# Product and residual between maximum and subtraction in VectorE's attention step

## The diff under test

On VectorE, in each step of the second stage, the subtraction of the maximum moves from ahead of the product and the residual to behind them. Its waits move with it, and so do the waits of the product and residual relative to it. The maximum, the reciprocal and the small operations stay where they were, and no instruction is added or dropped. The programs of the other engines are the same.

```diff
                     nc.vector.reciprocal(RD[:, g % 2, :], bank(5)[:, P * (g % 2):P * (g % 2) + P]).then_inc(rd_done, 1)
-                if n < NT:
-                    dve.wait_ge(mx_done, n + 1)
-                    need(dve, pt_done, 2 * (n - 2))
-                    nc.vector.tensor_tensor(SB[:, n % 3].rearrange("p (h k) -> p h k", h=H), sc,
-                                            MX[:, n % 2, :].unsqueeze(2).to_broadcast([P, H, SEQ]), ALU.subtract).then_inc(sub_done, 1)
...
                 m = n - L_X1
                 if 0 <= m < NT:
                     nc.vector.tensor_tensor(X[:, m, 0:D], bank(7)[:, P:2 * P], X[:, m, 0:D], ALU.add).then_inc(x1_done, 1)
+                if n < NT:
+                    dve.wait_ge(mx_done, n + 1)
+                    need(dve, pt_done, 2 * (n - 2))
+                    nc.vector.tensor_tensor(SB[:, n % 3].rearrange("p (h k) -> p h k", h=H), sc,
+                                            MX[:, n % 2, :].unsqueeze(2).to_broadcast([P, H, SEQ]), ALU.subtract).then_inc(sub_done, 1)
                 stage3_late(s)
```

## The computation

```python
def xattn(Q, K, V, ...):
    q, k, v = split_heads(Q @ Wq.T + bq), split_heads(K @ Wk.T + bk), split_heads(V @ Wv.T + bv)
    scores = jnp.einsum('bhqd,bhkd->bhqk', q, k) * scale
    probs = jax.nn.softmax(scores, axis=-1)
    out = jnp.einsum('bhqk,bhkd->bhqd', probs, v)
    return merge_heads(out) @ Wo.T + bo

def ffn(x, ...):
    expert_idx = jnp.argmax(x @ Wr.T + br, axis=-1)
    ...                                  # relu(x W1 + b1) W2 + b2 of the chosen expert

x = x + xattn(layernorm(x), ctx, ctx, ...)
x = x + ffn(layernorm(x), ...)
```

## Baseline

| what | value |
|---|---|
| median of three runs | 532.06 us |
| the profiled execution's own time | 529.22 us |
| its span | 527.3 us |
| TensorE matmuls busy | 467.8 us (89%) |
| VectorE busy | 408.1 us (77%) |
| ScalarE busy | 313.3 us (59%) |
| GpSimd busy | 235.8 us (45%) |
| chain that ended last | TensorE 70%, VectorE 12%, issue 9% |
| mean granted clock of TensorE | 0.964 |

### One profiled run, no edit

One profiled execution on the slowest core, in us unless ns is written; L12 is line 12 of the kernel. 1 busy time (PEld: TensorE's weight loads), 2 busy tenths in 40 slices (PEclk: granted clock), 3 DMA queues, 4 the chain that ended last, 5 costly groups with the idle time before them and its releaser, 6 DMA issues.

```text
span 527.3 us, 19080 instructions
## 1 busy us (share of the span) xinstructions
PE 467.8 (89%) x6467; PEld 354.7 (67%) x6468; DVE 408.1 (77%) x1066; ACT 313.3 (59%) x584; POOL 235.8 (45%) x391
## 2 busy tenths in 40 slices
PE   1999967899999999999999999587488599999992
PEld 1666624566666666666766667487477599999992
DVE  6889656778998999999899897567285467777871
ACT  1677755666666666666566665245145367777770
POOL 7233311221236637365472755527457245445452
PEclk9999999999999999999999999789599899999997
DMA  8455211001011112021110391202112212222210
GB/s 266 121 157 145 55 25 21 17 19 19 18 21 42 39 23 54 17 49 36 26 50 17 75 368 40 63 22 68 45 43 81 79 56 73 68 58 67 67 57 1
DMA packets 32487, 33.87 MB, mean 64 GB/s; under 512 B 6419, under 2 KB 25750, under 8 KB 32160
## 3 DMA queue, kind: packets, MB, share of 16 engines
q1 hardware_dynamic: 28096, 24.36, 17.6%
q0 software_dynamic: 4320, 8.53, 4.6%
HBM read 19.14 MB, written 9.99 MB: 55 GB/s over the span
## 4 chain that ended last, share of the span: by engine, by line
PE 70%; DVE 12%; issue 9%; SPq 3%; DMA 2%; ACT 2%; POOL 1%; DVEq 0%; POOLq 0%
PE PS L979 12%; PE PS L992 11%; PE PS L866 10%; PE PS L879 10%; PE PS L949 5%; PE PS L958 4%; DVE MX L659 3%; PE PS L850 3%; PE PS L855 3%; PE PS L837 3%; PE PS L903 2%; PE PS L907 2%; PE PS L964 2%; PE PS L914 2%; PE PS L841 1%
## 5 line engine op out<-in xcount | busy, mean ns | idle before, releaser
L428 POOL TENSOR_TENSOR VP<-BIG,C 128x128 f32<-128x128 f32 x128 | 56.4, 463 | 128.5 <-PE PS L958 124.9
L450 POOL DMA_INDIRECT out<-SB,BIG x71 | 69.2, 975 | 79.6 <-DVE SB L810 73.2
L659 DVE TENSOR_REDUCE MX<-PS 128x16 f32<-128x1024 f32 x64 | 78.2, 1222 | 27.8 <-PE PS L879 26.4
L866 PEld LDWEIGHTS PS<-C,SB 128*128 128x128 f32 x512 | 53.6, 140 | 66.6 <-ACT SB L514 35.0
L866 PE MATMUL PS<-C,SB 128*128 128x128 f32 x512 | 83.9, 286 | 7.1 <-ACT PT L502 6.8
L979 PE MATMUL PS<-BIG,KM 128*128 128x128 f32 x568 | 83.7, 290 | 0.6 <-issue 0.2
L514 ACT ACTIVATE SB<-SB 128x1024 f32<-128x1024 f32 x64 | 67.7, 1058 | 20.8 <-DVE SB L667 19.1
L667 DVE TENSOR_TENSOR SB<-PS,MX 128x1024 f32<-128x1024 f32 x64 | 77.4, 1209 | 1.7
L992 PE MATMUL PS<-KM,SB 128*128 x568 | 77.8, 281 | 0.6 <-ACT SB L531 0.6
L979 PEld LDWEIGHTS PS<-BIG,KM 128*128 128x128 f32 x568 | 75.0, 201 | 3.5 <-issue 2.9
L443 POOL DMA_INDIRECT rows<-X,DESTI x64 | 63.7, 995 | 22.3 <-issue 15.3
(11 more groups left out here) (116 smaller groups left out, 690.1 us busy)
## 6 DMA issues: line engine op xcount, KB each, us to landing
BIG<-rows SPq DMA_DIRECT2D x71, 66.0 KB
X<-in_x SPq DMA_DIRECT2D x16, 256.0 KB, 3.3
PT<-in_ctxT SPq DMA_DIRECT2D x16, 256.0 KB, 2.8
KM<-BIG SPq DMA_DIRECT2D x256, 16.0 KB
BIG<-in_we SPq DMA_DIRECT2D x1, 2576.0 KB, 10.3
KM<-in_w SPq DMA_DIRECT2D x1, 2048.0 KB, 14.6
out<-SB,BIG POOLq DMA_INDIRECT x71, 2.2
rows<-X,DESTI POOLq DMA_INDIRECT x64
```

The costliest lines, as they stand in the source:

```text
L428: last = nc.gpsimd.tensor_tensor(dst, v, own, ALU.mult)
L450: nc.gpsimd.indirect_dma_start(out=out, out_offset=bass.IndirectOffsetOnAxis(ap=RT[:, s.r, ID:ID + 1].bitcast(i32), axis=0), in_=YO[:, s.r ...
L659: nc.vector.tensor_reduce(MX[:, n % 2, :], sc, axis=AX.X, op=ALU.max).then_inc(mx_done, 1)
L866: last = nc.tensor.transpose(bank(4)[:, i * P:(i + 1) * P], SB[:, n % 3, hp * P:(hp + 1) * P], ident)
```

## Measured

New time over old: 1.0064, so slower.

The changed kernel takes 535.49 us (median of 20 runs, 532.93 to 537.88), the kernel before, measured beside it, 532.25 us (20 runs). The ratio is 1.0064, with a 95% interval of 1.0046 to 1.0082: slower by 3.4 us, with an interval of 2.4 to 4.4 us. The profiled execution took 532.93 us, with a span of 531.0 us; before it was 529.22 and 527.3 us.

A forecast was written before the change was run, and what follows sets the result against it. The prediction took TensorE to bound the kernel where the change acts. Sixteen stalls behind reciprocals, 6 us, less 1.5 us of gains made 4.5 us slower: 536.5 us, with a range of 530.5 to 541.

The forecast's parts named there:

- free in ordinary steps: Attention steps without a reciprocal: ScalarE stood idle 0.73 us before its next copy, so an exponential 0.4 us later fits.
- a stall of TensorE behind each reciprocal: Every fourth step: the later subtraction pushes ScalarE's copy of the first transposes back about 0.35 us, and TensorE stands still.
- the case it held most likely: Whole kernel: a time within 1% of before, chance 0.55, against 0.09 for faster and 0.36 for slower by over 1%.
- 16 reciprocals of 0.38 us: Steps with a reciprocal in the attention stage: sixteen stalls of TensorE at 0.38 us each, making 6 us of loss.
- The delay itself: VectorE's subtraction, and so ScalarE's exponential, start about 0.4 us later, as product and residual start 0.2 us apart.
- the slack: ScalarE at a reciprocal: nothing left between exponential, NUM copy until 227.11 us and the transposes' copy at 227.21 us.
- The gains: VectorE and TensorE in the attention stage: closer instructions and shorter waits, counted as 1.5 us against the loss.
- less waiting for reciprocal and residual: TensorE's waits for the reciprocal (1.5 us over six) and for the residual (2.3 us in all) may shrink.
- closer instructions on VectorE: VectorE: instructions that do not depend on one another overlap by 0.08 us; the subtraction behind the maximum does not.
- A loss that it had called free: Most steps: the later subtraction fits even if product and residual first wait for TensorE's matmuls, so no cost.
- The way to the other side: VectorE's chain, as at 198 to 209 us: 0.1 us overlap in 64 steps gives back some 5 us, 527 us.

The follow-up runs named there:

- the four experiments: Subtraction first at reciprocals only (532.94 us); product and residual first there only (535.41); the change, exponential behind ScalarE's copy (529.10); the kernel before with that exponential order (531.19).

## Looking back

### Why the prediction was right, and where its terms were off

**The main cause.** The kernel became slower, 532.25 to 535.49 us, because the later subtraction makes ScalarE's exponential late, and in ScalarE's fixed order the copy of the next step's first transposes stands behind it. TensorE, which bounds this stage, can't start its second transposes before that copy. The time is lost in the steps behind a reciprocal: 13 steps, 3.96 us before, 4.15 to 4.29 us after, 3.5 us in sum. With ScalarE's order changed as well, so that the exponential stands behind that copy, the changed kernel has these steps at 3.96 us again, though the subtraction starts as late behind the reciprocal (1.20 us behind its start, 0.87 us in the kernel before). From the scores of tile 12 to those of tile 61 (step n makes the scores of tile n) the kernel before takes 196.72 us and the changed kernel 201.00 us; with that order on ScalarE it takes 197.35 us, with the old order on VectorE in the reciprocals' steps alone 197.48 us, with the new order in those steps alone 200.10 us. The whole times are 529.10, 532.94 and 535.41 us beside 531.29 us for the kernel before; the first also holds a gain of 1.5 us at the start of the stage, and the profiled executions of the other two a loss of 1.8 and 1.5 us there at a granted clock of 0.50 (1.2 GHz).

The clock is not the cause: from 100 to 300 us it is 1.00 (2.4 GHz) before and after.

**The forecast** was 536.5 us, 4.5 us slower, by this mechanism: free in ordinary steps, a stall of TensorE behind each reciprocal. The measured loss is 3.4 us. Direction, place and mechanism were as told, and the ratio of 1.0064 lies within 1%, the case it held most likely. A step, which it put at about 4.1 us, lasted 4.01 us in the mean before (196.72 us for 49). Three terms of the sum were off.

*The number and the size of the stalls.* It counted 16 reciprocals of 0.38 us, 6 us, where its own reading had the copy pushed back by 0.35 us. Between tile 12 and tile 61 there are 13: in the first one's step no product exists yet that could go ahead of the subtraction, the last one's step has no subtraction any more, and the one of step 63 is followed by no scores. Behind that one TensorE's second transposes start 2.63 us behind the first, where it was 2.15 us: a fourteenth stall, in the tail behind the last scores. Of the 13, ten cost 0.27 or 0.28 us, the others 0.19, 0.19 and 0.33 us.

The delay itself was as told. With the new order in the reciprocals' steps alone, the exponential of step 39 starts 0.22 us ahead of the next first transposes (230.22 and 230.44 us), where it was 0.62 us (225.89 and 226.51), so it lost 0.40 us. In the changed kernel it lost 0.47 us in the same step (229.04 and 229.19), as there the reciprocal itself is late, for the reason told below.

But the slack was larger. It was read between the end of the numerators' copy (227.11) and the start of the transposes' copy (227.21), 0.1 us. Instructions on ScalarE start before the record of the one ahead has ended: the copy of the transposes starts 1.11 us behind the exponential when nothing else holds it (229.04 to 230.15). Before, that would have been 225.89 + 1.11 = 227.00, 0.21 us ahead of its actual start. 0.40 − 0.21 = 0.19 us is the stall with the new order in the reciprocals' steps alone (4.15 us for 3.96), and 0.47 − 0.21 = 0.26 us that of the changed kernel. Behind every other reciprocal from step 19 on, such as that of step 35, the exponential stood 0.54 us ahead of the transposes and the slack was 0.12 us; there a delay of 0.40 us makes 0.28 us.

The Trainium skill, "Perfetto Trace Analysis", section "DVE / Act Engine Instruction", says that the reported end of such an instruction is the acknowledgement of its last write, while the next may begin its prefetch once execution is done. The trace agrees: the numerators' copy starts at 230.00 us, the exponential's record ends at 230.10 us.

*The gains did not come.* It set 1.5 us against the loss: less waiting for reciprocal and residual, and closer instructions on VectorE. In six steps TensorE waits for the reciprocal, 1.5 us in sum before and after, and these steps last 4.25 us in both. The maximum stays ahead of the reciprocal, and nothing ahead of the reciprocal was taken away. The 2.3 us of waits for the residual were two waits, each listed once for the weight load and once for the matmul, and both behind the last scores (at 322.8 and 337.7 us, the last scores at 318.0 us); one of them is left after the change, with 1.0 and 0.7 us. The overlap on VectorE is real in the trace (product and residual start within a subtraction's or reciprocal's last 0.1 us), but it was there before too, ahead of the product, and VectorE isn't what these steps wait for.

*A loss that it had called free.* In a step with the routing's rank matmuls the product waits 0.56 us for them, behind the maximum. VectorE's next step, with routing positions and a reciprocal, then runs late, and TensorE's denominators wait for the reciprocal: 0.12 to 0.20 us in five steps, 0.7 us. In step 39 the reciprocal starts 2.51 us behind the scores where it was 2.29 us, and the denominators start at 227.59 us, 0.05 us behind its end at 227.54 us; before it was 0.16 us (224.94 and 224.78). It is there too (4.09 us for step 39) with the exponential behind ScalarE's copy and with the old order in the reciprocals' steps alone, and gone (3.95 us) with the new order in the reciprocals' steps alone, where the rank step has the old one.

**The sum by what was measured:** 3.5 us behind reciprocals, 0.7 us of late reciprocals and 0.15 us in one step make 4.3 us in the attention steps. That this is so near the forecast's 4.5 us is luck: its stalls were 2.5 us too many, and against that stand 1.5 us of gains that did not come and 0.7 us of late reciprocals that it had at nothing. The profiled spans differ by 3.7 us and the medians by 3.2 us. The first scores start 0.3 us later in the changed kernel's profile. What follows the last scores lasts 208.4 us in the changed kernel's profile, 209.3 us in that of before, and 208.4 to 209.4 us in those of the four experiments; whether these 0.9 us are given back by the change or differ from one execution to the next isn't settled.

**The way to the other side** that the forecast named, 527 us with ScalarE absorbing the delay, did not happen. It was reckoned from 0.1 us in each of 64 steps, which is 6.4 us and not 5. ScalarE has the time in the sum (61.9% busy from 100 to 300 us after the change) but not at the place where the copy is due.

**Reading the busy share.** Busy times by engine between 100 and 300 us (time, then PE, PEld, DVE, ACT, POOL, clock, DMA share and GB/s), first of before:

```profile
100.00:300.00 200.00, 198.84 (x3589) 133.07 (x3587) 182.60 (x371) 127.95 (x224) 93.65 (x202) 1.00 0.14 31
```

And of the changed kernel:

```profile
100.00:300.00 200.00, 197.07 (x3515) 131.16 (x3516) 177.51 (x361) 123.81 (x219) 90.52 (x198) 1.00 0.13 30
```

TensorE's matmuls are busy 98.5% of the time where it was 99.4%, a fall of 0.9%, while the same steps take 2.2% longer (201.00 / 196.72) and the window holds 2.1% fewer matmul records (3515 for 3589). The Trainium skill, "Perfetto Trace Analysis", section "Identifying the Most-Contended Engine", calls the matmul busy share a poor measure of how near a kernel is to its bound, because matmuls are pipelined. The trace agrees: the stall of 0.26 us behind a reciprocal shows as 0.16 us of idle time in the row at 230.79 us.

### What to carry to other kernels

Moving work later on an engine that isn't the bottleneck costs what it pushes into the bottleneck's next due date, and that may pass through a third engine's fixed order: look at what stands behind the delayed instruction there. The tightest step decides, not the mean one; here every fourth had 0.1 to 0.2 us of slack for a delay of 0.4 us. Read slack from start to start of a busy stretch, and not from a record's end, and when a delay must be taken, see whether the instruction that is late can stand behind the one that is due.

### What the runs showed that was not expected

An instruction on VectorE behind the reciprocal has a shorter record: the subtraction 1.16 us at 229.05 us, directly behind it, and 1.22 us elsewhere; the product 0.23 us there and 0.29 us elsewhere. And the exponential behind ScalarE's copy went with a step 2 of 3.0 us, where the kernel before and the changed kernel had 4.54 us, all at a granted clock of 1.00 (2.4 GHz): a gain at the start of the stage that wasn't looked for, in one profile of each kernel. Two kernels with the old order on ScalarE had 5.0 us there, at 0.50 (1.2 GHz) from 78 to 80 us, though they do in these steps what the kernel before does.
